# A decoder layer on 8 cores: row maxima scheduled two steps earlier in the second attention, and one mask product for each half of a near score

## What was changed

TURN_LAG goes from 1 to 3, so the deadline of each group's side units lies two steps earlier; the turns stay where they were. In a near step's bank the second piece (block u + 2, 132 columns) now stands first and the first piece behind it, so that the 264 columns that need a mask are adjacent. One product per head, with the identity as weights and a mask of 264 columns as moving operand, takes the place of two products per head of 132 columns each. The mask tile is stored in the order 0, 2, 1, 3 for that, by two copies on GpSimd in place of one, and the side units look their masks up through `mask_of`.

```diff
-        self.pieces = [(u, 0, NQ, 0), (u + 2, LATE, MASKED, NQ)] if near else [(u, 0, NQ, 0)]
+        self.pieces = [(u, 0, NQ, MASKED), (u + 2, LATE, MASKED, 0)] if near else [(u, 0, NQ, 0)]
...
-TURN_LAG = 1
+TURN_LAG = 3
...
+        def mask_of(j):
+
+            return own_mask[:, 2 * j + 1 if j < 2 else 2 * (j - 2), :]
...
-                    mm = masked(bank[:, 2 * P:4 * P], lambda j: own_mask[:, j, c0 - LATE:c1 - LATE], 2)
+                    mm = masked(bank[:, 2 * P:4 * P], lambda j: mask_of(j)[:, c0 - LATE:c1 - LATE], 2)
...
-                        mm = masked(bank[:, 2 * P * x:2 * P * (x + 1)], lambda j: own_mask[:, j, c0:c1], 0)
+                        mm = masked(bank[:, 2 * P * x:2 * P * (x + 1)], lambda j: mask_of(j)[:, c0:c1], 0)
...
-                for j, q0, w, c in s.pieces:
+                for x, (j, q0, w, c) in enumerate(s.pieces):
                     for ab in range(BOTH):
                         mm = eng.matmul(bank[:, ab, c:c + w], keys_of(s.near, s.pair)[:, keys(j)],
-                                        qpad_of(s.near, s.pair, ab)[:, q0:q0 + w], start=(c == 0), stop=True,
+                                        qpad_of(s.near, s.pair, ab)[:, q0:q0 + w], start=(x == 0), stop=True,
                                         skip_group_check=True)
                 if s.near:
-                    for j, q0, w, c in s.pieces:
-                        for ab in range(BOTH):
-                            mm = eng.matmul(bank[:, ab, c:c + MASKED], identr[:, :], own_mask[:, j, :], start=False,
-                                            stop=True, skip_group_check=True)
+                    for ab in range(BOTH):
+                        mm = eng.matmul(bank[:, ab, 0:2 * MASKED].rearrange("p (x n) -> p x n", x=2), identr[:, :],
+                                        own_mask[:, 2 * s.u:2 * s.u + 2, :], start=False, stop=True, skip_group_check=True)
...
-            eng.tensor_copy(own_mask[:], own_mask_in[:]).then_inc(i_masks, 1)
+            for first, last in ((0, 2), (2, 0)):
+                op = eng.tensor_copy(own_mask[:, first // 2::2, :], own_mask_in[:, last:last + 2, :])
+            op.then_inc(i_masks, 1)
```

## The computation

```python
# x: (4, 512, 256), cross_input: (4, 1024, 128), D = 16
att = jnp.where(causal, einsum('bhqd,bhkd->bhqk', q, k) * scale, -inf)
y = einsum('bhqk,bhkd->bhqd', softmax(att), v)
attc = einsum('bhqd,bhkd->bhqk', qc, kc) * scale
y = y + einsum('bhqk,bhkd->bhqd', softmax(attc), vc)
return y @ Wp + bp
```

## The kernel as it stood

| what | before |
|---|---|
| TensorE busy in the whole span | 332.0 us, 84% |
| VectorE, ScalarE busy | 213.2 us (54%), 152.7 us (39%) |
| chain that ended last | PE 66%, DVE 9%, issue 6%, ACT 6%, DMA 6% |
| spans of the eight cores | 382.6 to 393.0 us |
| granted TensorE clock of the cores | 0.952, 0.956 (cores 0, 1), 0.882 to 0.892 (cores 2 to 7) |
| one reduction of a 128x512 score (VectorE, L1587) | 686 ns, 46 of them |

### Its profile

The page is one execution under the profiler, slowest core; times in us unless marked ns, Lnnn a source line. Parts: engine busy times, 40 slices in busy tenths (PEclk is TensorE's granted clock), DMA queues, the critical chain, the costliest instruction groups (busy, mean ns, idle before and its releaser), DMA issues.

```text
span 393.0 us, 7876 instructions; the slowest of 8 cores (382.6 to 393.0 us)
## 1 busy us (share of the span) xinstructions
PE 332.0 (84%) x2513; PEld 229.2 (58%) x2516; DVE 213.2 (54%) x456; ACT 152.7 (39%) x289; POOL 71.5 (18%) x94
## 2 busy tenths in 40 slices
PE   1899998999999998999887988998998989885061
PEld 1334456676798887786554646755755756542031
DVE  0158977465566643106397674574574451466863
ACT  1334423422333334104413344464555664436601
POOL 2138601311332236900000000100100000000020
PEclk9988888888888888889999999999999996998585
DMA  7963672455477638330122202202400000000000
GB/s 172 308 164 94 161 163 64 102 127 118 101 153 156 150 76 262 81 81 0 25 66 68 42 16 52 62 1 52 90 24 2 2 3 1 2 0 0 0 1 27
DMA packets 21430, 30.12 MB, mean 77 GB/s; under 512 B 6544, under 2 KB 14480, under 8 KB 21392
## 3 DMA queue, kind: packets, MB, share of 16 engines
q1 hardware_dynamic: 21120, 29.37, 31.6%
q10 hardware_dynamic: 272, 0.26, 0.2%
HBM read 10.39 MB, written 0.26 MB: 27 GB/s over the span
## 4 chain that ended last, share of the span: by engine, by line
PE 66%; DVE 9%; issue 6%; ACT 6%; DMA 6%; DVEq 4%; SPq 2%; ACTq 0%
PE ps_o L1095 7%; PE ps L1069 7%; PE ps_o L792 5%; PE ps L920 4%; PE ps_s L763 3%; PE ps_s L837 3%; PE ps_s L1025 3%; PE ps L730 3%; PE ps_o L810 2%; PE ps_o L837 2%; PE ps L837 2%; DMA qk<-qk 2%; PE ps_s L765 2%; DMA wxp<-in_L_xattn_Wp 2%; PE ps_s L810 2%
## 5 line engine op out<-in xcount | busy, mean ns | idle before, releaser
L1331 ACT ACTIVATE probs<-ps 128x520 f32<-128x520 f32 (+1 forms) x80 | 50.7, 647 | 55.2 <-PE ps L1069 40.7
L1240 ACT ACTIVATE p_wide<-ps_s 128x512 f32<-128x512 f32 (+1 forms) x48 | 25.3, 526 | 53.9 <-PE ps_s L768 53.9
L1770 POOL TENSOR_TENSOR pl_wide<-p_wide 128x512 f16<-128x512 f32 (+1 forms) x32 | 26.2, 826 | 80.9 <-ACT p_wide L1240 80.6
L1398 DVE TENSOR_REDUCE mx<-ps 128x1 f32<-128x512 f32 (+1 forms) x64 | 28.1, 483 | 14.6 <-PE ps L733 14.6
L1587 DVE TENSOR_REDUCE mx_half<-ps_s 128x1 f32<-128x512 f32 x46 | 30.6, 686 | 8.5 <-PE ps_s L1025 8.2
L792 PE MATMUL ps_o<-v,p_wide 128*128 128x64 bf16 (+1 forms) x480 | 31.9, 202 | 0.1
L792 PEld LDWEIGHTS ps_o<-v,p_wide 128*128 128x128 bf16 x480 | 29.2, 104 | 4.2 <-issue 3.1
L1069 PE MATMUL ps<-qpad_c,keys_c 128*128 128x260 f32 x128 | 30.2, 324 | 0.1
L792 PE MATMUL ps_o<-v,pl_wide 128*128 128x65 bf16 x320 | 30.2, 202 | 0.0
L1069 PEld LDWEIGHTS ps<-qpad_c,keys_c 128*128 128x128 f32 x128 | 21.4, 195 | 13.8 <-issue 12.3
L763 PE MATMUL ps_s<-qk 128*128 128x512 f32 (+1 forms) x64 | 26.1, 408 | 0.9 <-DVE qk L1500 0.9
(11 more groups left out here) (273 smaller groups left out, 669.9 us busy)
## 6 DMA issues: line engine op xcount, KB each, us to landing
qk<-qk SPq DMA_DIRECT2D x48, 256.0 KB, 3.6
keys_c<-st_ck SPq DMA_DIRECT2D x8, 256.0 KB, 3.7
wv<-in_L_attn_Wv SPq DMA_DIRECT2D x1, 1024.0 KB, 9.4
w1n<-in_L_ffn_w SPq DMA_DIRECT2D x1, 1024.0 KB, 14.6
wq<-in_L_attn_Wq SPq DMA_DIRECT2D x1, 1024.0 KB, 15.8
wk<-in_L_attn_Wk SPq DMA_DIRECT2D x1, 1024.0 KB, 18.4
w2n<-in_L_ffn_w SPq DMA_DIRECT2D x1, 1024.0 KB, 18.0
wo<-in_L_attn_Wo SPq DMA_DIRECT2D x1, 1024.0 KB, 8.5
```

What stands on the lines that cost most here:

```text
L1331: eng.activation(probs[:, s.t % PRING, :, 0:w], score_bank(s)[:, :, 0:w], ACT.Exp, scale=SCALE2)\
L1398: op = eng.tensor_reduce(mx[:, s, qt:qt + 1], ps[:, bank, c:c + P * (qt + 1)], AX.X, ALU.max)
```

## On the chip

The changed kernel takes 384.69 us (median of 4 runs, 377.62 to 385.45), the kernel before 395.22 us (median of 4, 394.98 to 395.84).

The account below looks back on a forecast made before the run. TensorE's own stream was taken to bound the kernel where the change acts. Turns' waits 5.5 us plus masks 2.0 us less 0.8 us for new side-bank waits gave 6.7 us, hence 388.4 us, range 385.0 to 392.5 us.

Parts of the forecast that it names:

- The bound: Second attention: TensorE's own stream bounds the kernel, busy 13.0 to 14.1 us of each 15 us, VectorE and ScalarE some 8.
- The turns as nearly all of TensorE's idle time: Six turns wait 7.5 us for the last VectorE stage of the maxima; 5.5 us counted as gained by the earlier deadline.
- new waits: TensorE's waits for side banks, 0.9 us before, grow as VectorE is asked earlier; 0.8 us taken off the gain.
- The first turned group: Its ten side units all fall into step 0, VectorE needs 6.9 us for them as before; no gain counted.
- The masks: TensorE's mask products: 64 of 132 columns, 10.0 us, become 32 of 264 columns, 8.0 us; 2.0 us saved.
- the lucky end: The dip to a granted clock of 0.77 around 320 to 335 us goes with the waits, up to 3 us more.
- The strongest counter-case: Step 0's side units idle TensorE, the clock falls for some 15 us, losing about 7.5 us: 396.9 us; chance of slower 0.07.
- The base of the sum: The whole kernel's old time, 395.1 us, from which the summed gain of 6.7 us was subtracted.

## Looking back

### Why the prediction was right in its direction and too small in its size

The main cause of the gain is that TensorE no longer waits at the turns for the last stage of the row maxima: with the deadline of the maxima two steps earlier and nothing else changed, these waits fell from 7.1 to 0.2 us and the second attention from 131.3 to 131.6 us to 123.7 to 124.0 us at a granted clock of 1.00. The single mask product adds 2.3 us more, down to 121.5 us. Of the 16.9 us between the slowest cores of the two profiled executions, some 10 us are this gain; 2.5 us are a fall to the lower clock late in the old kernel's second attention, 3.5 us lie ahead of that stage, where the old core ran at a clock of 0.81 and the new one at 0.99, and 0.9 us behind it. Two steps of the forecast failed: that TensorE's idle time is mostly the turns' waits, and that the old kernel's time, set by a core of low clock, is a base from which a gain can be subtracted.

- **The bound.** The forecast had TensorE's own stream as the bound of the second attention. That is right: the stage shrank by what left this stream, while VectorE's and ScalarE's busy time there stayed at 70 and 68 us. (The forecast read some 8 us of each 15 us for VectorE; in the last of its three stretches it was 2.3 us, which only strengthens the point.)
- **The turns as nearly all of TensorE's idle time: the first step that failed.** The forecast said that what idles TensorE is mostly the turns' waits, counted 5.5 of their 7.5 us as gained and took 0.8 us off for new waits, 4.7 us net; the deadline alone gave 7.6 us. The two counted terms came out: behind the first 21 us of the stage the turns' waits fell from 5.6 to 0.2 us, and the waits for side banks that VectorE has yet to read rose from 0.5 to 1.2 us. The work of one step covers nearly all of a turn's wait: with one step of lead in place of two 0.9 us were left. But the turns' 7.1 us were less than half of the 15.5 us in which TensorE was idle in the stage, and what else the earlier deadline changed stood in the sum at nothing. Turns of the halo rows had waited 1.5 us for a bank that ScalarE copies; that went, and 0.6 us of the kind came elsewhere. Waits for ScalarE's copies of the value sums fell from 2.7 to 1.9 us. Pauses for which the profile shows no wait fell from 0.9 to 0.3 us, and TensorE's busy time by 0.9 us with the same products. That is some 3 us together, the whole shortfall. Why these went was not traced; the halo turns that had waited belong to groups whose other turns had not waited for VectorE, so they didn't simply stand behind the long waits.
- **The first turned group: right.** Its ten units all fall into the first step, and the forecast counted no gain from its 1.6 us wait. The starts of the blocks of value products, in us from the first score of the stage, show it:

| block of value products | before | deadline alone |
|---|---|---|
| 9th | 42.95 | 42.58 |
| 21st | 80.22 | 77.31 |
| 40th | 129.54 | 121.73 |

  Up to the ninth block 0.4 us are gained (with two side units more done by then), by the last 7.8 us. In the first 21 us of the stage TensorE was idle for 3.2 us before and 3.1 us with the deadline alone: it had waited 1.6 us at the turn and 0.9 us for side banks, and then waited 2.3 us for side banks.
- **The masks: right.** Forecast 2.0 us; the products' busy time fell by 2.4 us (9.7 to 7.3 us), and adding the masks to the deadline shortened the stage by 2.2 to 2.3 us.
- **The clock at the end of the second attention: the lucky end came.** In one profiled execution of each kernel, three of eight cores of the kernel before showed 0.83 or 0.91 in the last 20 us of the stage, all eight with the masks alone, and none of 24 cores in the three kernels with an earlier deadline. On the slowest core of before it had cost some 2.5 us (134.0 against 131.3 to 131.6 us). The strongest counter-case, a fall of the clock for some 15 us while VectorE sets the pace of the first step, did not come: in the first 21 us of the stage seven of eight cores of the changed kernel kept 1.00. The eighth showed 0.92 there, which it doesn't owe to the change alone, since three of eight cores of the kernel before showed 0.92 too; its stage took 121.9 us against 121.4 to 121.7 us.
- **The base of the sum: the second step that failed.** The forecast took 395.1 us as the old kernel's time and subtracted from it. But the time is that of the slowest core, and in the old profile six of eight cores had a clock of 0.88 to 0.89 and spans of 387.6 to 393.0 us, while the two at 0.95 had 382.6 and 385.9 us. A gain of 10 us alone leads from 395.1 us to 385 us, the lower end of the range; the four executions of the new kernel in which at least one pair of cores had the low clock took 384.2 to 385.5 us, and the two in which none had took 377.0 and 377.6 us. The difference arises in the first attention, which the change doesn't touch. Busy time of 40 to 160 us, first cores 0 and 2 of before, then core 3 of after (PEclk is the number behind POOL's):

```profile
40.00:160.00 120.00, 108.44 (x1271) 82.20 (x1272) 75.64 (x184) 41.77 (x78) 40.12 (x40) 0.97 0.59 135
```

```profile
40.00:160.00 120.00, 114.72 (x1258) 87.85 (x1257) 71.48 (x180) 41.73 (x79) 37.96 (x40) 0.81 0.58 134
```

```profile
40.00:160.00 120.00, 107.30 (x1271) 80.97 (x1270) 76.79 (x185) 42.70 (x80) 41.21 (x42) 0.99 0.58 134
```

  With the masks alone, a kernel that gains 1.4 to 2.1 us between cores of like clock, one execution in which all cores had at least 0.944 took 386.94 us and the others 392.92 to 398.74 us. Within a single execution it shows too: in the profiled one of the kernel with one step of lead, cores 0 to 3 had 0.80 or 0.81 from 40 to 160 us and began the second attention at 202.2 to 210.8 us, cores 4 to 7 had 0.99 or 1.00 and began it at 191.7 to 199.6 us, and the stage then took 123.6 to 123.8 us on all eight. So most of what the 18 us have over the 10 goes with the clock, ahead of the stage and late in it. That no execution of the kernel before had all its cores at the higher clock, and two of six of the changed one had, may be chance: counted by pairs of neighbouring cores, 35 of 72 had the low clock in the kernels with an earlier deadline and 26 of 52 in those without, so nothing here says that the change affects it.

The Trainium skill, page "TensorE: Matmul & The Clock Gate", section "Seeing it yourself", describes a peak-current limiter that takes a whole die to 13/16 of the clock (81.2%). The 0.81 of the trace agrees with that figure; that it takes the whole die doesn't agree: in the kernel before cores 2 and 3 show 0.81 in this stretch, cores 0 and 1 of the same die 0.97 and 1.00. What sets the clock in this case no run shows.

### What to carry to other kernels

Where an engine takes its work in order, put other work between it and a result that it would wait for; here one or two steps of 1.5 us took a wait of 1.6 us away. Read the longest wait against the length of a step. But add up all of the engine's idle time before one cause is called most of it: here the named waits were 7.1 of 15.5 us, and smaller things that changed along with them were worth another 3 us. Before a difference is subtracted from a kernel's time, look at the clock and span of every core: here the slowest core's time held some 7 us that went with the clock. Two products with the same weights on adjacent columns that became one saved 32 products, 32 weight loads and 2.4 of 9.7 us: a product of 132 columns had cost 0.15 us, one of 264 columns cost 0.23 us.

### What the runs showed of the hardware that was not expected

The lower clock came and went in pairs of neighbouring cores (0 and 1, 2 and 3, 4 and 5, 6 and 7): in the 31 executions whose clocks are on record, 61 of 124 pairs had both cores under 0.92, 63 neither, and none had one of each; in some executions a single pair of the chip was low.

A short wait can be followed by half the clock. In the kernel before, cores 3 and 2 both waited 1.55 us at the last group's turn, and then went on with one more pause, of 0.86 us on core 3 and 0.36 us on core 2. Busy time around it, first core 3, then core 2 (columns as above):

```profile
320.00:324.00 4.00, 2.45 (x26) 1.85 (x25) 1.15 (x4) 1.52 (x3) 0.00 (x0) 1.00 0.01 2
324.00:328.00 4.00, 3.06 (x31) 1.77 (x29) 1.11 (x2) 2.74 (x6) 0.00 (x0) 1.00 0.01 2
328.00:332.00 4.00, 4.00 (x38) 3.38 (x36) 0.00 (x0) 2.40 (x4) 0.00 (x0) 1.00 0.00 0
```

```profile
320.00:324.00 4.00, 2.38 (x19) 1.55 (x19) 1.20 (x4) 2.25 (x4) 0.00 (x0) 1.00 0.01 4
324.00:328.00 4.00, 3.62 (x27) 2.74 (x27) 0.69 (x1) 2.53 (x5) 0.00 (x0) 0.74 0.01 4
328.00:332.00 4.00, 4.00 (x25) 2.07 (x24) 0.42 (x1) 1.13 (x3) 0.00 (x0) 0.50 0.00 0
```

With the same wait behind them, core 3 stayed at 2.4 GHz and core 2 fell to 1.2 GHz (0.50) for some 7 us, with 25 products in 4 us where core 3 made 38. So the wait is not by itself enough; without it, in one profiled execution each of the three kernels with the earlier deadline, none of 24 cores fell in the last 20 us of the stage.
